# First normalisation's sums added on TensorE and read from PSUM, expert biases multiplied at the attention's end, sorted rows turned a period ahead

**Profile.** One profiled execution on the slowest core, in us unless ns is written; L12 is line 12 of the kernel. 1 busy time (PEld: TensorE's weight loads), 2 busy tenths in 40 slices (PEclk: granted clock), 3 DMA queues, 4 the chain that ended last, 5 costly groups with the idle time before them and its releaser, 6 DMA issues.

```text
span 362.6 us, 12236 instructions
## 1 busy us (share of the span) xinstructions
PE 324.4 (89%) x4742; PEld 218.8 (60%) x4742; DVE 269.5 (74%) x689; ACT 159.4 (44%) x429; POOL 123.4 (34%) x197
## 2 busy tenths in 40 slices
PE   7649998999999999999999999888998699689992
PEld 3225565666666665656565655675665239689991
DVE  6756789666667999999999988364554277959994
ACT  2114474555566655556465656421543312203331
POOL 1074543000000545563324442362000022404996
PEclk9896999999999999999999999999999996589998
DMA  8950413454482265995910000000000000216101
GB/s 217 261 146 32 150 44 102 123 151 124 153 209 81 64 146 156 188 242 172 221 28 3 2 4 2 5 2 2 2 2 4 0 0 3 83 38 231 32 30 58
DMA packets 36584, 31.80 MB, mean 88 GB/s; under 512 B 4792, under 2 KB 33480, under 8 KB 36400
## 3 DMA queue, kind: packets, MB, share of 16 engines
q1 hardware_dynamic: 34240, 27.42, 27.4%
q0 software_dynamic: 1280, 3.15, 3.3%
q10 hardware_dynamic: 1008, 0.46, 0.5%
HBM read 23.32 MB, written 7.70 MB: 86 GB/s over the span
## 4 chain that ended last, share of the span: by engine, by line
PE 79%; DVE 6%; issue 4%; ACT 4%; DMA 3%; POOL 2%; SPq 1%; POOLq 0%; DVEq 0%
PE ps L1238 9%; PE ps L1558 9%; PE ps L1184 9%; PE ps L1221 9%; DMA ctx_sorted<-room 3%; PE ps L1194 3%; PE ps L1137 3%; PE ps L1158 3%; PE ps L1305 3%; PE ps L1271 3%; PE ps L1150 3%; ACT pT L1033 2%; PE ps L1381 2%; PE ps L1478 2%; PE ps L1128 2%
## 5 line engine op out<-in xcount | busy, mean ns | idle before, releaser
L914 ACT ACTIVATE pT<-ps 128x512 f32<-128x512 f32 x128 | 73.7, 609 | 81.3 <-PE ps L1194 75.5
L792 POOL TENSOR_TENSOR rstd<-veps,minus_half 128x1 f32<-128x1 f32 x32 | 19.2, 600 | 115.4 <-DVE veps L432 115.4
L467 DVE TENSOR_REDUCE m_pad<-ps 128x8 f32<-128x1024 f32 x32 | 39.1, 1220 | 16.2 <-PE ps L1221 16.2
L443 DVE TENSOR_TENSOR p_sb<-qk_sb,heads 128x512 f32<-128x512 f32 x64 | 44.0, 687 | 1.6 <-DMA ident_bf<-c_ident_bf 1.2
L470 DVE TENSOR_REDUCE m_pad<-ps 128x8 f32<-128x1024 f32 x32 | 38.9, 1215 | 0.0
L857 POOL TENSOR_TENSOR rs<-ve,half 128x2 f32<-128x2 f32 x16 | 13.9, 871 | 73.1 <-DVE ve L670 72.9
L1221 PE MATMUL ps<-p_sb,qk_sb 32*128 32x512 f32 x256 | 38.4, 671 | 0.0
L1184 PE MATMUL ps<-p_sb,qk_sb 32*128 32x512 f32 x256 | 37.1, 644 | 0.0
L1558 PE MATMUL ps<-mexp,pT 128*128 128x128 f32 x256 | 33.4, 286 | 1.8 <-DVE room L774 1.2
L1238 PE MATMUL ps<-pT,p_sb 128*32 128x128 f32 x1024 | 34.6, 276 | 0.0
L1558 PEld LDWEIGHTS ps<-mexp,pT 128*128 128x128 f32 x256 | 31.5, 200 | 2.5 <-DVE pT L748 1.6
(11 more groups left out here) (189 smaller groups left out, 671.6 us busy)
## 6 DMA issues: line engine op xcount, KB each, us to landing
room<-mask_rows SPq DMA_DIRECT2D x32, 128.0 KB, 3.7
wkv_sb<-wkv SPq DMA_DIRECT2D x23, 128.0 KB, 2.0
kv_sorted<-room SPq DMA_DIRECT2D x5, 512.0 KB, 3.2
w1t_sb<-w1t SPq DMA_DIRECT2D x8, 256.0 KB, 4.1
w_sb<-w SPq DMA_DIRECT2D x8, 256.0 KB, 4.9
kv_sb<-hot_rows SPq DMA_DIRECT2D x4, 512.0 KB, 4.4
ctx_sorted<-room SPq DMA_DIRECT2D x1, 1472.0 KB, 12.1
tk<-fside SPq DMA_DIRECT2D x1, 1024.0 KB
```

What stands on the lines that cost most here:

```text
L443: return dve.tensor_tensor(dst, rows.unsqueeze(1).broadcast_to([128, QUADS, S]), heads[:, 0, :].unsqueeze(2).broadcast_to([128, QUADS, S]) ...
L467: dve.tensor_reduce(m4[:, 0:2, 0:QUADS], ps[:, 0:2, :].rearrange("p g (j k) -> p g j k", j=QUADS), AX.X, ALU.max).then_inc(s["max_low"], 1)
L792: pool.tensor_tensor(rstd[:, :], veps[:, :], minus_half[:, :], ALU.pow)\
L914: act.activation(pT[:, t % 2, g, :, :], quad[4 + g], ACT.Exp).then_inc(s["exped"], 1)
```

**Starting point.**

| what | before |
|---|---|
| time, median of 3 runs (lowest to highest) | 366.38 us (363.73 to 366.94) |
| profiled execution: its own time / span of its records | 364.65 us / 362.6 us |
| busy: PE, DVE, ACT, POOL | 324.4, 269.5, 159.4, 123.4 us |
| chain that ended last: PE, DVE, ACT, POOL | 79%, 6%, 4%, 2% |
| first projection of the first normalisation starts | 286.71 us |
| first expert product: start, its 16 matmuls, at granted clock 0.50 | 316.05 us, 3.62 us |
| third expert product: start, its 16 matmuls, at granted clock 1.00 | 324.93 us, 2.02 us |
| last expert product's end / span's end | 355.45 us / 362.6 us |

**Computes.**

```python
# cross attention: every context row uses its bucket's Wk, Wv (8 buckets)
K_all = jnp.einsum('nd,edk->enk', kf, Wk_b); Kf = K_all[buckets, rows]
# last block, on x0 = layernorm(x); x + block(x0) is the output
y1 = _ln(x0 + _mha(x0, ...)) # out projection + bias, then the FIRST normalisation (g1, be1)
# mixture of 8 experts, one expert per row, 256 rows each at most
idx = jnp.argmax(softmax(y1 @ wg), -1)
h = einsum(disp, w1) + b1[:, None, :]
y = einsum(h, w2) + b2[:, None, :]     # no nonlinearity: b1 @ w2 + b2 is one row per expert
y2 = _ln(y1 + where(keep, gate * y[slot], 0))
```

**Change tried.** The out projection of a row is followed by a second matmul, identity by `y0`, that accumulates in the same PSUM bank; VectorE's statistics and scaling read PSUM, its addition is gone, and four banks are used in turn instead of three. The products b1 @ w2, one 8-column accumulation of four steps for each half before, become four products in separate 32-column groups (b1 padded to 32 columns), placed before the attention's last weighted sums; VectorE masks them while it copies them, and the sums over groups and experts are nine matmuls behind the last weighted sums. ScalarE, not GpSimd, makes the 16 blocks. The sorted rows of period p + 1 are turned in period p, ahead of that period's multiplications, and copied behind its other copies. Two experts' products and the routing move by one period or row; the last store goes from SyncE's queue to ScalarE's.

```diff
-EXPERT_PERIODS = (T - 1, T, T + 2, T + 4)
+EXPERT_PERIODS = (T - 1, T, T + 1, T + 3)
...
 # SP / ACT: the last two rows' store
-                    sp.wait_ge(s["last_rows"], 2)
+            act.wait_ge(s["last_rows"], 2)
+            act.dma_start(out[B - 2:B].rearrange("b s d -> s b d"), y0[:, B - 2:B, :]).then_inc(s["stored"], 16)
...
 # DVE
+            def expert_biases(h):
+                dve.wait_ge(s["cb_done"], h + 1)
+                dve.tensor_tensor(b1w2[:, 4 * h:4 * h + 4, :], quad[h],
+                                  pick_expert[:, 4 * h:4 * h + 4].unsqueeze(2).broadcast_to([128, 4, D]), ALU.mult)\
+                   .then_inc(s["b1w2_ready"], 1)
+            expert_biases(0)
+            expert_biases(1)
             mha_outputs(3)
             def z_stats(b, k):
+                if k == 0:
+                    dve.wait_ge(s["f_proj_done"], b + 1)
+                    dve.bn_stats(st16[:, b, :], bank[b % 4][:, 0:D]).then_inc(s["st_step"], 1)
...
             def z_scaled(b, k, scale):
+                src = bank[b % 4][:, 0:D] if k == 0 else z16[:, b, :]
+                dve.scalar_tensor_tensor(z16[:, b, :], src, mv16[:, b, 0:1], scale, ALU.subtract, ALU.mult)\
             def first_norm(b):
-                if b < B:
-                    dve.wait_ge(s["y0_biased"], b + 1)
-                    dve.wait_ge(s["f_proj_done"], b + 1)
-                    dve.tensor_tensor(z16[:, b, :], y0[:, b, :], bank[b % 3][:, 0:D], ALU.add)\
-                        .then_inc(s["z_ready"], 1)
             for b in range(B + 3):
                 first_norm(b)
-                if b == 13:
+                if b == 14:
                     route_picks(0)
-                if b == 16:
+                if b == 17:
                     gated(0)
...
 # POOL: its expert_biases(q), four 128x512 products crep x batchof -> cblk, is gone
...
 # ACT
-                if sort_group(p) is not None:
-                    copy_sorted(sort_group(p))
+                if sort_group(p) == 0:
+                    copy_sorted(0)
                 if live(p):
                     exp_group(p, 2)
...
                     kvs_copy(sort_group(p))
+                    if sort_group(p + 1) is not None:
+                        copy_sorted(sort_group(p + 1))
...
+            def bias_blocks():
+                act.wait_ge(s["crep_done"], 1)
+                act.copy(crep[:, :], bank[3][:, 0:128]).then_inc(s["crep_copied"], 1)
+                act.wait_ge(s["crep_copied"], 1)
+                for b in range(B):
+                    act.activation(cblk[:, b, :], crep[:, :], ACT.Identity, scale=batchof[:, b:b + 1])\
+                       .then_inc(s["cblk_ready"], 1)
+            bias_blocks()
             for b in range(B):
                 turned_row(b)
...
 # PE
             def scores_by_key(t):
-                    pe.wait_ge(s["srtT_copied"], sort_group(t - 1) + 1)
+                    pe.wait_ge(s["srtT_copied"], min(sort_group(t - 1) + 2, SORT_GROUPS))
...
-                if sort_group(p) is not None:
-                    turn_sorted(sort_group(p))
+                if sort_group(p) == 0:
+                    turn_sorted(0)
...
                 if sort_group(p) is not None:
+                    if sort_group(p + 1) is not None:
+                        turn_sorted(sort_group(p + 1))
                     sorted_kv(sort_group(p), p)
...
+            def first_biases(h):
+                for c in range(FC):
+                    mm = pe.matmul(quad[h][group(c)], b1t_sb[:, c, :], w2_sb[:, 4 * h:4 * h + 4, c, :],
+                                   start=True, stop=True, skip_group_check=True)
+                mm.then_inc(s["cb_done"], 1)
+            def expert_rows():
+                pe.wait_ge(s["b1w2_ready"], 2)
+                for e in range(E):
+                    pe.matmul(bank[3][:, 0:128], pick_expert[:, :], b1w2[:, e, :], start=(e == 0), stop=False)
+                pe.matmul(bank[3][:, 0:128], pick_expert[0:E, :], b2_sb[:, :], start=False, stop=True)\
+                  .then_inc(s["crep_done"], 1)
+            first_biases(0)
+            first_biases(1)
             mha_weighted(3)
+            expert_rows()
             pe.wait_ge(s["aT_ready"], 4)
             def project_and_turn(m):
                 if m < B:
-                    if m >= 3:
-                        pe.wait_ge(s["z_ready"], m - 2)
-                    pe.matmul(bank[m % 3][:, 0:D], aT[:, m, :], ow_sb[:, :], start=True, stop=True)\
+                    if m == 3:
+                        pe.wait_ge(s["crep_copied"], 1)
+                    if m >= 4:
+                        pe.wait_ge(s["w_ready"], m - 3)
+                    pe.matmul(bank[m % 4][:, 0:D], aT[:, m, :], ow_sb[:, :], start=True, stop=False)
+                    pe.wait_ge(s["y0_biased"], m + 1)
+                    pe.matmul(bank[m % 4][:, 0:D], ident[:, :], y0[:, m, :], start=False, stop=True)\
                       .then_inc(s["f_proj_done"], 1)
-                if m < 2 * FC:
-                    h, c = divmod(m, FC)
-                    mm = pe.matmul(quad[7 - 4 * h][0:E], b1t_sb[:, c, :], w2_sb[:, 4 * h:4 * h + 4, c, :],
-                                   start=(c == 0), stop=(c == FC - 1))
-                if m == 11:
-                    for e in range(E):
-                        pe.matmul(bank[3][:, 0:128], pick_expert[:, e, :], b1w2[0:E, e, :], ...)
...
             for m in range(B + 6):
                 project_and_turn(m)
-                if m == 16:
+                if m == 17:
                     turn_picks(0)
-                if m == 17:
+                if m == 18:
                     spread_hot(0)
-                if m == 18:
+                if m == 19:
                     spread_hot(1)
-                    place(0)
-                if m == 19:
+                if m == 20:
                     ffn(0)
+            place(0)
```

More of the change, by code:

```diff
@@ L73, in decoder_kernel @@
         w2_sb = sb("w2_sb", [128, E, FC, D])
-        b1t_sb = sb("b1t_sb", [128, FC, E])
+        b1t_sb = sb("b1t_sb", [128, FC, 32])
         b2_sb = sb("b2_sb", [E, D])
@@ L128, in decoder_kernel @@
                     for i in range(2))
-        lnden, rdens = (p_sb[:, i, 0:2, :, :].rearrange("p u r k -> p u (r k)") for i in range(2))
+        rdens, lnden = (p_sb[:, 1, 2 * i:2 * i + 2, :, :].rearrange("p u r k -> p u (r k)") for i in range(2))
         vaug = loop_room[:, 2048:4096].rearrange("p (u h c) -> p u h c", u=4, h=H)
@@ L163, in decoder_kernel @@
         cblk = p_sb[:, 0, :, :, :].rearrange("p j r k -> p (j r) k")
-        pick_expert = sb("pick_expert", [E, E, 128])
-        pick_all = sb("pick_all", [E, 128])
+        pick_expert = sb("pick_expert", [128, 128])
         st16 = sb("st16", [128, B, 6])
@@ L296, in _ @@
                       (wg_sb[:, :], wg), (samepos[:, :], c_samepos), (rank[:, :, :], c_rank),
-                      (batchof[:, :], c_batchof), (pick_all[:, :], c_pick_expert[:, E, :]),
-                      (pick_expert[:, :, :], c_pick_expert[:, 0:E, :])]
+                      (batchof[:, :], c_batchof), (pick_expert[:, :], c_pick_expert)]
             nloads[0] = len(small)
@@ L375, in _ @@
             hot_to_all(1)
[L376 to L379, removed]
-                    sp.wait_ge(s["last_rows"], 2)
+            for i in range(B // 2 - 1):
+                sp.wait_ge(s["out_rows"], 2 * i + 2)
                 sp.dma_start(out[2 * i:2 * i + 2].rearrange("b s d -> s b d"), y0[:, 2 * i:2 * i + 2, :])\
@@ L657, in _ @@
                     mha_values(i + 1)
+            def expert_biases(h):
[5 more added lines that the diff above has]
+            expert_biases(1)
             mha_outputs(3)
             def z_stats(b, k):
-                dve.wait_ge(s["z_ready"], B * k + b + 1)
-                dve.bn_stats(st16[:, b, :], z16[:, b, :]).then_inc(s["st_step"], 1)
+                if k == 0:
+                    dve.wait_ge(s["f_proj_done"], b + 1)
+                    dve.bn_stats(st16[:, b, :], bank[b % 4][:, 0:D]).then_inc(s["st_step"], 1)
+                else:
+                    dve.wait_ge(s["z_ready"], b + 1)
+                    dve.bn_stats(st16[:, b, :], z16[:, b, :]).then_inc(s["st_step"], 1)
             def pair_variance(b, k):
@@ L675, in z_scaled @@
                 dve.wait_ge(s["mv_step"], B * (k + 1) + b + 1)
-                dve.scalar_tensor_tensor(z16[:, b, :], z16[:, b, :], mv16[:, b, 0:1], scale, ALU.subtract, ALU.mult)\
+                src = bank[b % 4][:, 0:D] if k == 0 else z16[:, b, :]
+                dve.scalar_tensor_tensor(z16[:, b, :], src, mv16[:, b, 0:1], scale, ALU.subtract, ALU.mult)\
                    .then_inc(s["w_ready"], 1)
@@ L858, in pair_power @@
                     .then_inc(s["rs_ready"], 1)
[L860 to L868, removed]
             def out_row(b):
@@ L879, in _ @@
                 pair_power(i, 0)
-                if i >= 5:
-                    expert_biases(i - 5)
-            expert_biases(3)
             for i in range(B // 2):
```

(44 more changed lines are left out.)

**After the run.** Run time went down by 2.7%.

The kernel after the change took 356.00 us, median of 4 runs (352.88 to 361.05), against 366.29 us before (median of 4 runs, one more than stood in the table of before). The ratio of 0.9733, with a 95% interval of 0.9667 to 0.9798, compares fast executions alone and leaves out the one of 361.05 us, so it isn't the quotient of these two medians. The profiled execution of after is that longest one (span 359.2 us); a second trace of the same kernel has a span of 350.1 us. That first stretch, at which the change doesn't aim, took between 62.4 and 65.9 us in the seven traces, in no order by kernel.

A forecast was written before the change was run, and what follows sets the result against it. TensorE's bias products were taken to pace the normalisation's first half, and VectorE, at about 1.16 us per row, to follow later. The terms 8 + 0.8 - 1 + 1 + 0.4, about 9 us, gave 357 us, range 352 to 363 us.

The forecast's parts named there:

- TensorE's eight bias products: First half of the first normalisation: about 0.95 us each beside a projection, so rows come every 1.4 us; the change removes them.
- Four column groups cost 1.07 us per half and fit into the wait.: Before the attention's last sums: the bias products cost 1.07 us per half, within TensorE's 2.19 us wait for the exponentials.
- The nine sums add 0.7 us ahead of the first projection.: Nine row sums, 2.5 us or more before, fall mostly into the wait for the last normalised weights; 0.7 us added.
- VectorE needs 0.95 us a row, and the first expert product comes near 308 us.: Normalisation: VectorE drops from about 1.16 to 0.95 us per row; first expert product near 308 instead of 316, saving 8 us.
- In the sort, five waits of 0.4 us go and the first turn ahead waits for its rows: 1 us net.: Sort: five waits of about 0.4 us go, but the first turn ahead asks before its rows land; net gain 1 us.
- Behind the first expert product, a full clock saves 1.6 us, half of it counted.: Behind the first expert product: TensorE's full clock saves 1.6 us more, of which 0.8 enters the sum.
- ScalarE's 16 copies and the identity matmul give back 1 us.: ScalarE's 16 new copies and TensorE's extra identity matmul cost 1 us, subtracted from the gain.
- The last store's other queue saves 0.4 us.: Kernel's end: moving the last store to another queue saves 0.4 us.
- The way to no gain: the clock falls at the start of the normalisation, and a row takes 1.49 us.: Normalisation: at the lower clock a row's matmuls grow from 1.06 to 1.49 us, 24 us for 16 rows; time 364.5 us.

**Why the prediction was right.**

The prediction said 357 us, in a range of 352 to 363, and 356.0 us came. The main cause is the one it named: TensorE's eight bias products (about 0.95 us each) set the pace of the normalisation's first half, and they now run in TensorE's wait for the exponentials. VectorE's last operation on the eighth row, the last row with such a product beside it, started 14.62 us behind the first projection before, and 9.94 us behind it after: 4.7 of the 8.4 to 8.8 us by which the first expert product came closer to the first projection. With the bias products and their sums put back into the loop, and the 16 blocks back on GpSimd, the kernel took 363.0 us, 9.3 us more than the whole change on the same chip; the stretch from the first projection to the first expert product took 30.75 us instead of 20.91, and 6.1 us of the difference were there by the eighth row.

The other 4 us or so of the stretch are less clear. They lie behind the eighth row, where before TensorE did the nine sums between the projections (VectorE waited 1.85 us there), TensorE's clock fell to 0.50, and GpSimd's products for the blocks ran beside VectorE. No run takes these apart.

Step by step:

- *Four column groups cost 1.07 us per half and fit into the wait.* Right: all eight took 1.92 us, against 7.6 us in the loop, and the attention's last sums began 2.12 us after the first exponential, as before (283.47 - 281.35 before, 288.14 - 286.02 after). The Trainium skill, "TensorE: Matmul & The Clock Gate", section "Measured speedup vs the span model", gives 2.38 times for three such column tiles of 32; here four groups gave 7.6 / 1.92, 4.0 times, in fp32.
- *The nine sums add 0.7 us ahead of the first projection.* A little short: that stage grew by 1.2 us, and shrank by 1.0 us when the sums went back into the loop.
- *VectorE needs 0.95 us a row, and the first expert product comes near 308 us.* Right in the mechanism, lucky in the number. The terms given (15 us for the rows from 287.5, 1.5 for the routing, 3 for the last rows) add up to 307, and 308 was written. A row took 1.01 us, so 16 rows took 1 us more than counted, which made up for it: the product came 20.55 and 20.91 us behind the first projection, where 308 - 287.5 is 20.5. The addition is the small part, and smaller than its slot of 0.2 us: with VectorE's addition alone put back, two rows took 2.19 us instead of 2.02, the stretch 1.8 us more and the kernel 356.1 us instead of 353.7, part of it in stages ahead.
- *In the sort, five waits of 0.4 us go and the first turn ahead waits for its rows: 1 us net.* The mechanism was right, the size was not: 3.1 us in the two traces of the whole change. A period fell by 0.60 us (8.79 to 8.19), because 0.4 us was the idle time in the profile, which starts at the modelled end of the matmul before; from start to start the wait cost 0.54 us, and the multiplications shortened by 0.07 us more. The first group turned a period ahead, which has to wait for its rows' load, lost next to nothing in these two traces, and 0.6 to 0.8 us in three traces of kernels that differ from the change elsewhere; there the stage's gain was 2.2 to 2.5 us. With the sorted rows alone turned in their own period again the stage took 52.16 us instead of 49.10.
- *Behind the first expert product, a full clock saves 1.6 us, half of it counted.* Wrong: the clock fell to 0.50 again while TensorE was idle for most of 308 to 310 us, the product took 3.76 us, and the last stage lost only 0.3 to 0.6 us. With TensorE kept busy there, the clock held, the product took 2.03 us and the last stage 1.8 us less; whether the whole time falls with it stayed open.
- *ScalarE's 16 copies and the identity matmul give back 1 us.* Not seen: the copies took 4.79 us, and the stretch came out as counted without the 1 us. What the prediction left out is the other side of this move: before, three of VectorE's operations behind the eighth row took 0.91 to 1.17 us beside GpSimd's products, and their like took 0.22 to 0.35 us elsewhere.
- *The last store's other queue saves 0.4 us.* No: the end follows GpSimd's last row by 2.95 us in both traces (359.65 to 362.6, 356.25 to 359.2); the store of the two rows that GpSimd finishes last still goes by SyncE.
- *The way to no gain: the clock falls at the start of the normalisation, and a row takes 1.49 us.* It didn't come about; the clock held at 1.00 until about 310 us. The price was right: with the bias products back, the clock fell behind the sums, and the projections then came every 1.49 us. The 364.5 us named for this case follow from its 24 us only to within half a microsecond.

So it is partly luck that 356.0 lies so near 357. Over the stages, in a second trace of the changed kernel, the gain is 10.9 us, where 9.2 were summed up: 2.1 us too little for the sort and 1 us too much given back, against 0.6 us too much for the clock and the store and 0.8 us too much for the sums and the stretch.

**What to carry to other kernels.**

Matmuls with few output columns cost TensorE the same as wide ones: a bias product, 8 columns over 512, took 0.95 us in the loop, and the sort's products, 128 columns over 256, four in 1.82 us, so 0.91 us for two of them. Where they are steps of one contraction, give each step its own column group, put them where TensorE waits for another engine, and let a later pass add the groups. Moving an addition from VectorE to TensorE pays only once TensorE is not the limit: with the bias products still in the loop, the normalisation took 30.75 us with the sums on TensorE and 29.34 us without. A copy that another engine waits for is best made a period ahead; price its wait by the distance between starts (0.54 us here), not by the idle time that the profile shows (0.37 us).

**What the runs showed of the hardware.**

VectorE's statistics and scaling took the same from PSUM as from SBUF: 0.29 and 0.33 us against 0.29 and 0.34 us for 128x128 in fp32. The Trainium skill, "VectorE: DVE Perf Modes", section "Rules for kernel authors", offers a choice for work on a matmul's output: accept the plain rate from PSUM, or copy to SBUF first when many operations follow. For these two, in fp32, the trace shows no time that a copy could win back.

Some of VectorE's operations were slower beside GpSimd's. In the kernel before, one on 128x64 took 0.92 us while GpSimd's product on 128x512 ran (309.11 to 310.15 us), and 0.22 us in the kernel after, where no such product ran. TensorE then waited, 2.04 us in all until 310.84 us, for the row that VectorE wrote behind it; what this costs the whole time, no run shows by itself.

The clock fell behind an idle TensorE, and also behind a busy one. With the addition back and no identity matmul, it was 0.50 from about 290 to 314 us, after TensorE had been busy 0.55 of the 2 us from 288 to 290 us; VectorE, at 1.1 us a row, hid it. In the whole change, whose TensorE was busy 1.86 of 2 us in the rows, it held there, and fell only around the routing. But in the kernel before it fell at about 302 us, when TensorE's records had filled 2.00 of the 2 us from 298 to 300 and 1.69 of those from 300 to 302, with the nine sums of 8 rows each running. The traces don't say why.
